# Leaf slots of their own for the first routed net, filled within the routing loop, and three of four solved systems scaled on GpSimd

## The chip, the cores and the metric

One core of a Trainium2 chip runs the whole program. The metric is the device time of one execution in microseconds (us), the median of several runs; a profiled execution of the same kernel gives the trace.

## The reference, cut to what matters

There are 16 sequences of 512 tokens with 256 features, in float32. Two layers follow each other; each has a gated attention part and a gated feed-forward part, with a layer norm ahead of each. Two pieces matter here.

The attention of the second layer is a delta rule in chunks. The kernel uses chunks of 16 tokens. Per sequence, head and chunk it needs the inverse of a unit lower triangular 16 by 16 matrix, and that inverse, multiplied by beta column by column, goes into a scan over the chunks:

```
T   = tril(Bi @ KiT, k=-1)
inv = inv(eyeC + T)
Ui  = inv @ (Vi - Bi @ W_t)
```

The feed-forward part of the second layer has three nets, q, k and v. In each, every token walks down a binary tree of 15 nodes to one of 16 leaves, and goes through the two small matrices of its own leaf. Softmax attention over the three results ends the layer:

```
for _ in range(DEPTH):
    score = einsum('nd,nd->n', xf, node_w[cur]) + node_b[cur]
    cur = 2 * cur + 1 + (score >= 0)
leaf = cur - N_NODES
hidden = relu(x @ w1[leaf] + b1[leaf]); out = hidden @ w2[leaf] + b2[leaf]
attn = softmax(q @ k.T * scale); result = attn @ v
```

## The kernel before

Every engine has its own program; semaphores order them. The queues are written out by hand, and an engine executes its instructions strictly in the order of its program, so a wait holds up all that stands behind it. The sequence of work has four stages.

**Stage A, four rounds of four sequences** (`Fori(0, ROUNDS)`, PE from L1603). All of the first layer and the attention of the second. Late in each round stands the part that the change touches. TensorE makes the chunk products row by row (`prods`, L1698 to L1716) from keys that GpSimd and ScalarE expand (`expand_keys`, L768; `expand_odd_keys`, L963), ScalarE reads them back (L982), GpSimd zeroes the buffer of the solution (L792), and VectorE solves the triangular systems, one row of the four after the other (L1355 to L1359): `start_solve` (two transposes, L1316, and a memset, L1322), 15 columns of a multiply and a subtract each (L1335, L1338), and `end_solve`, which scales by beta (two instructions, L1345) and transposes back (two instructions, L1350). Then follow the 32 steps of the scan, in which all engines hand over to each other.

GpSimd's order in this part is a loop over s (L779 to L792): the keys times beta of row s (`beta_keys`, L766), octets 2 and 3 of the keys of row s-1, octets 0 and 1 of row s (L775), then, once the products of row s-1 are done, the zeroing of its solution.

At the head of its program SyncE fills the slots in DRAM (`xin`) of the three nets with finite numbers, 2 MB at a time, each behind the last (L655 to L658), while stage A runs.

**Stage B, the routing loop**, four rounds of four sequences (PE from L1807). The layer norm, the scores of the nodes, the one-hot leaf of each token for all three nets (`ohb`), a running count of the tokens of each leaf (L1453), which GpSimd multiplies by the one-hot rows (L816), and from that, by small matmuls, the rank of each token within its leaf (`rank`, L1839, copied by ScalarE in L1078). ScalarE leaves the tokens themselves in `h_tok` (L1075).

After the loop a plan is made (L1457 to L1494): a leaf takes as many tiles of 128 slots as it fills, the leaves of a net lie behind each other, and the slot of a token is the start of its leaf plus its rank. Only when all tokens are counted are the starts known. Then GpSimd scatters the rows of `h_tok` to the slots with indirect DMAs of 128 rows of 1 KB each, 64 for q, then 64 for k, then 64 for v (L821 to L824).

**Stage C, the leaves**: 80 tiles for each net, 16 per pass of a loop (PE L1881 to L1900). SyncE loads groups of four tiles from the slots (`load_group`, L684, four groups in flight), TensorE turns a tile (L1860), multiplies by the first matrix of its leaf and then by the second, and ScalarE stores the results four tiles at a time (L1108). SyncE waits for all scatters of a net before it loads its first group (L688).

**Stage D**: GpSimd gathers the results back (L829), and softmax attention ends the kernel (PE from L1955).

## Time and profile before

| what | us |
|---|---|
| median of 3 runs | 3178.29 (3178.09 to 3180.07) |
| the profiled execution | 3178.64 |
| its span | 3176.7 |
| TensorE busy | 2544.9 |
| VectorE busy | 1801.9 |
| GpSimd busy | 1153.0 |

The span is the time from the first to the last instruction; the profiled execution's own time holds 1.9 us more. TensorE is the busiest engine, but its busy time is an average over stages with different limits, so what a change is worth is read from the stage that it touches.

### The profile page before, as it was taken

The page shows a single profiled execution, that of the slowest core. Times are in us where ns is not written, and L with a number is a line of the kernel's source. Part 1 is how long each engine was busy: PE and PEld are TensorE (multiplying, and loading weights), DVE is VectorE, ACT ScalarE, POOL GpSimd, SP SyncE. Part 2 cuts the span into 40 slices and gives each one's busy share as a digit, 9 for nine tenths or more (in the row PEclk, how much of TensorE's full clock was granted, in tenths as well). Part 3 has the DMA queues.
Part 4 walks back from the last instruction along what each step waited for, and adds up shares of the span by engine and source line. Part 5 has one row for each costly group of instructions (what it writes and reads, how often), then busy time and mean ns, then how long its engine had stood idle before and what let it go on. Part 6 is the DMA issues. An engine that isn't in the chain of part 4 may idle for free.

```text
span 3176.7 us, 134751 instructions
## 1 busy us (share of the span) xinstructions
PE 2544.9 (80%) x58488; PEld 1837.2 (58%) x58489; DVE 1801.9 (57%) x3888; ACT 1397.5 (44%) x3258; POOL 1153.0 (36%) x1781
## 2 busy tenths in 40 slices
PE   5988669798866879896688889568878249999998
PEld 4544668554456865445586544558745148885554
DVE  2366765436677543667755266685556236664444
ACT  2338345333843534375354436635433124443443
POOL 0244434023252412316242330724201577416662
PEclk9998566799956679995667999666688679999999
DMA  8600000200000020000001000000130369874442
GB/s 303 216 27 1 4 1 0 81 1 27 1 4 1 0 81 1 1 27 3 2 0 53 28 1 27 2 2 1 53 148 27 139 214 331 292 240 139 134 139 90
DMA packets 149076, 225.66 MB, mean 71 GB/s; under 512 B 11824, under 2 KB 124784, under 8 KB 148336
## 3 DMA queue, kind: packets, MB, share of 16 engines
q1 hardware_dynamic: 72816, 96.86, 9.3%
q10 hardware_dynamic: 57600, 75.51, 6.6%
q0 software_dynamic: 18432, 50.36, 4.8%
q8 instruction: 130, 2.13, 0.3%
q14 instruction: 98, 0.80, 0.1%
HBM read 109.44 MB, written 113.25 MB: 70 GB/s over the span
## 4 chain that ended last, share of the span: by engine, by line
PE 65%; DVE 15%; issue 7%; ACT 5%; POOL 5%; DMA 1%; SPq 1%; ACTq 0%; DVEq 0%; POOLq 0%
PE ps L1567 61%; DVE mem L1335 3%; DVE mem L1338 3%; POOL xin_slots_q L823 2%; PE ps L1860 2%; ACT mem L918 1%; POOL mem L758 1%; DVE mem L1345 1%; POOL mem L762 1%; PE ps L1910 1%; DVE mem L1316 1%; DVE mem L1226 1%; DVE mem L1350 1%; POOL mem_c L816 1%; SPq L651 1%
## 5 line engine op out<-in xcount | busy, mean ns | idle before, releaser
L1567 PE MATMUL ps<-mem 32*32 32x32 f32 (+4 forms) x50656 | 1352.2, 234 | 272.1 <-issue 126.5
L1567 PEld LDWEIGHTS ps<-mem 32*32 32x32 f32 (+1 forms) x50656 | 970.4, 143 | 644.1 <-issue 580.7
L1567 PE MATMUL ps<-mem_c 128*128 128x128 f32 (+4 forms) x2152 | 504.8, 374 | 28.6 <-POOL mem_c L816 15.1
L1567 PE MATMUL ps<-mem,mats 128*32 128x128 f32 (+4 forms) x2624 | 365.9, 369 | 145.3 <-DVE mem L1296 46.6
L796 POOL TENSOR_TENSOR mem<-mem,tabs 128x64 f32<-128x64 f32 x1024 | 268.8, 293 | 442.1 <-PE ps L1567 311.3
L1003 ACT ACTIVATE mem<-mem,tabs 128x64 f32<-128x64 f32 x1024 | 290.8, 339 | 314.1 <-PE ps L1567 236.4
L1567 PEld LDWEIGHTS ps<-mem,mats 128*128 128x128 f32 (+2 forms) x2624 | 279.0, 202 | 234.3 <-issue 77.3
L1567 PEld LDWEIGHTS ps<-mem_c 128*128 128x128 f32 (+2 forms) x2152 | 301.7, 193 | 145.1 <-issue 131.7
L1093 ACT ACTIVATE mem_c<-ps,mem_c 64x128 f32<-64x128 f32 x240 | 87.3, 364 | 228.4 <-PE ps L1567 199.5
L758 POOL TENSOR_TENSOR mem<-mem 128x1024 f32<-128x1024 f32 x48 | 111.6, 2365 | 199.2 <-ACT mem L918 199.2
L1860 PE MATMUL ps<-mats,mem_c 128*128 128x128 f32 x480 | 91.7, 274 | 91.0 <-DMA mem_c<-xin_slots_q 90.2
L1278 DVE SCALAR_TENSOR_TENSOR mem<-mem,scal 128x512 f32<-128x512 f32 x192 | 127.6, 746 | 59.2 <-ACT mem L932 59.2
L1504 DVE COPY mem_c<-ps 128x256 f32<-128x256 f32 x240 | 102.2, 426 | 94.1 <-PE ps L1567 94.1
L1498 DVE COPY mem_c<-ps 128x256 f32<-128x256 f32 x240 | 100.0, 417 | 90.5 <-PE ps L1860 90.5
L736 POOL TENSOR_TENSOR mem<-mem,derived 128x512 f32<-128x512 f32 x64 | 87.3, 1400 | 169.7 <-ACT mem L878 169.7
L1860 PEld LDWEIGHTS ps<-mats,mem_c 128*128 128x128 f32 x480 | 67.6, 141 | 115.3 <-issue 91.4
L982 ACT ACTIVATE mem<-ps 128x384 f32<-128x384 f32 x128 | 62.9, 491 | 152.6 <-PE ps L1567 152.5
L1397 DVE TENSOR_TENSOR mem<-mem,ps 128x64 f32<-128x64 f32 x256 | 56.8, 222 | 114.7 <-ACT mem L1009 114.7
L1235 DVE RECIPROCAL mem<-mem 128x256 f32<-128x256 f32 x16 | 26.4, 1710 | 164.5 <-ACT mem L893 164.5
L1381 DVE TENSOR_TENSOR mem<-mem,tabs 128x64 f32<-128x64 f32 x512 | 116.9, 286 | 0.0
L829 POOL DMA_INDIRECT mem_c<-yout_slots_v,mem_c x64 | 60.9, 952 | 141.3 <-DMA yout_slots_v<-mem_c 74.5
L1335 DVE TENSOR_TENSOR mem<-mem 128x60 f32<-128x60 f32 (+7 forms) x240 | 104.6, 436 | 9.4
(164 smaller groups left out, 3435.2 us busy)
## 6 DMA issues: line engine op xcount, KB each, us to landing
x_rows<-mem ACTq DMA_DIRECT2D x32, 512.0 KB, 3.1
mem_c<-x_rows SPq DMA_DIRECT2D x32, 512.0 KB, 4.2
mem<-in_x ACTq DMA_DIRECT2D x20, 512.0 KB, 6.7
xin_slots_q<-mats SPq DMA_DIRECT2D x5, 2048.0 KB, 7.5
xin_slots_k<-mats SPq DMA_DIRECT2D x5, 2048.0 KB, 7.5
xin_slots_v<-mats SPq DMA_DIRECT2D x5, 2048.0 KB, 7.5
mem_c<-xin_slots_q SPq DMA_DIRECT2D x20, 512.0 KB, 5.8
yout_slots_q<-mem_c ACTq DMA_DIRECT2D x20, 512.0 KB, 6.1
```

What stands on the lines that cost most here:

```text
L736: last = nc.gpsimd.tensor_tensor(halves(s, dst)[:, k], h[s][:, k, 0:T], keep.broadcast_to([P, T]), ALU.mult)
L758: nc.gpsimd.tensor_tensor(unit(s, VF), unit(s, VF), unit(s, TAP_UNIT[j]), ALU.add).then_inc(v_added.sem, 1)
L796: last = nc.gpsimd.tensor_tensor(slot_of(s, kind), each_head(by_chunk(s, src)[:, :, c], K2), own([P, K2]), ALU.mult)
L1003: last = nc.scalar.activation(slot(q, kind)[:, :, :, hh], chunk_of(q, src, c), ACT.Copy, scale=own_head[:, hh:hh + 1])
L1278: last = nc.vector.scalar_tensor_tensor(halves(s, dst)[:, k], padded_halves(s, u)[:, k, j:j + T], sc("conv", (m * K2 + k) * TAPS + j), hal ...
L1335: nc.vector.tensor_tensor(tmp, colj, rowj, ALU.mult).then_inc(solve_mul.sem, 1)
L1338: nc.vector.tensor_tensor(left, left, tmp, ALU.subtract).then_inc(solve_sub.sem, 1)
L1381: last = nc.vector.tensor_tensor(slot_of(s, "products"), each_head(by_chunk(s, QMASK)[:, :, c], K2), own_upto.unsqueeze(1).broadcast_to([P ...
L1498: nc.vector.tensor_copy(ht[i % 4], turn_slot(i)).then_inc(t_held.sem, 1)
L1504: nc.vector.tensor_copy(ys[i // GT][:, i % GT, :], ps[:, 6 + i % 2, 0:D]).then_inc(y_held.sem, 1)
L1567: return nc.tensor.matmul(dst, lhsT, rhs, start=start, stop=stop)
L1860: last = nc.tensor.transpose(turn_slot(i)[:, k * P:(k + 1) * P], xs[i // GT % XG][:, i % GT, k * P:(k + 1) * P], mat("ident"))
```

## The change

The first net, q, gets slots of its own: 64 tiles for each of its 16 leaves, so that the slot of a token is leaf times 8192 plus rank, and no count over all tokens is needed. The bases come from four small matmuls a row against the one-hot rows, behind the wait for the selected counts; VectorE adds them to the ranks; TensorE ends a round of the routing loop when those sums are done. GpSimd scatters the 16 tiles of a round at the end of that round, behind its four selects. The tensor of q's slots grows from 80 to 1024 tiles, and the fill from 5 to 64 pieces of 2 MB. In stage C SyncE reads the block numbers of four tiles from a table (`blocks`) and loads tile by tile; the groups of k and v are also loaded with four DMAs in place of one. The plan has three more small steps and one more matmul.

In the solve, GpSimd scales rows 0, 1 and 2, each behind a wait for the last subtract of that row; VectorE transposes such a row back within the next row's columns, behind column 7, and scales only row 3 itself.

```diff
+OWN_BLOCKS = LEAVES * TILES
+FILL_OWN = OWN_BLOCKS // BT
...
+        def scale_inverse(engine, s):
+            for g in range(K2):
+                bcol = unit(s, BETAP).rearrange("p (k j m e) -> p k m j e", k=K2, j=C, m=2)[:, g, :, :, 0]
+                last = engine.tensor_tensor(solve[s][:, :, 2 * g:2 * g + 2], solve[s][:, :, 2 * g:2 * g + 2],
+                                            bcol.unsqueeze(1).broadcast_to([P, C, 2, C]), ALU.mult)
+            return last
...
             for net in range(NETS):
-                for it in range(0, NB):
+                before, n = (FILL_OWN + (net - 1) * NB, NB) if net else (0, FILL_OWN)
+                for it in range(0, n):
                     sp.dma_start(xin_fill[net][it], filler).then_inc(filled.sem, 16)
-                    sp.wait_ge(filled.sem, it * 16 + 16 * (net * NB + 1))
+                    sp.wait_ge(filled.sem, it * 16 + 16 * (before + 1))
...
             def load_group(net, it, a):
-                sp.dma_start(xs[a], xin_groups[net][it, a]).then_inc(xs_loaded[a].sem, 16)
+                for t in range(GT):
+                    sp.dma_start(xs[a][:, t, :], xin_groups[net][it, a][:, t, :]).then_inc(xs_loaded[a].sem, 16)
+            def load_own_group(it, a):
+                where = nc.values_load_multi_w_load_instructions(blocks[:, bass.ds(it * BT + a * GT, GT)], engines=[mybir.EngineType.SP],
...
+                for t in range(GT):
+                    sp.dma_start(xs[a][:, t, :], own_blocks[where[t]]).then_inc(xs_loaded[a].sem, 16)
+            sp.wait_ge(planned.sem, 1)
+            sp.wait_ge(scattered[0].sem, 16 * TILES)
+            for a in range(XG):
+                load_own_group(0, a)
+            with sp.Fori(0, NB - 1) as it:
+                for a in range(XG):
+                    sp.wait_ge(t_turned.sem, t_turned.at(it, a * GT + GT - 1))
+                    load_own_group(it + 1, a)
...
                         nc.gpsimd.tensor_tensor(unit(s - 1, SOLVE), zeros(K2 * T), zeros(K2 * T), ALU.add).then_inc(solve_zero.sem, 1)
+                    if s >= 2:
+                        pool.wait_ge(solve_sub.sem, solve_sub.at(it, s - 2, C - 2))
+                        scale_inverse(nc.gpsimd, s - 2).then_inc(solve_scaled.sem, 1)
...
-            with pool.Fori(0, ROUNDS) as it:
+            pool.wait_ge(filled.sem, 16 * (FILL_OWN + (NETS - 1) * NB))
+            for it in range(ROUNDS):
                 for s in range(NS):
                     pool.wait_ge(counted.sem, counted.at(it, s))
                     nc.gpsimd.tensor_tensor(rows_b[s].sel, rows_b[s].count, ohb[:, tokens_of(it, s)], ALU.mult).then_inc(selected.sem, 1)
+                for s in range(NS):
+                    pool.wait_ge(tok_held.sem, tok_held.at(it, s))
+                    pool.wait_ge(own_slot_done.sem, own_slot_done.at(it, s))
+                    for t in range((it * NS + s) * TT, (it * NS + s + 1) * TT):
+                        nc.gpsimd.indirect_dma_start(out=xin[0][:, :], out_offset=bass.IndirectOffsetOnAxis(ap=own_slots[:, t:t + 1], axis=0),
+                                                     in_=h_tok[:, t, :], in_offset=None).then_inc(scattered[0].sem, 16)
             pool.wait_ge(planned.sem, 1)
-            pool.wait_ge(filled.sem, 16 * NBODY)
-            for net in range(NETS):
+            for net in range(1, NETS):
...
                 def end_solve(s):
-                    dve.wait_ge(solve_sub.sem, solve_sub.at(it, s, C - 2))
-                    for g in range(K2):
-                        bcol = unit(s, BETAP).rearrange("p (k j m e) -> p k m j e", k=K2, j=C, m=2)[:, g, :, :, 0]
-                        last = nc.vector.tensor_tensor(solve[s][:, :, 2 * g:2 * g + 2], solve[s][:, :, 2 * g:2 * g + 2],
-                                                       bcol.unsqueeze(1).broadcast_to([P, C, 2, C]), ALU.mult)
-                    last.then_inc(solve_scaled.sem, 1)
                     dve.wait_ge(solve_scaled.sem, solve_scaled.at(it, s))
...
                     for j in range(C - 1):
                         solve_column(s, j)
-                    end_solve(s)
+                        if s and j == 7:
+                            end_solve(s - 1)
+                dve.wait_ge(solve_sub.sem, solve_sub.at(it, NS - 1, C - 2))
+                dve.wait_ge(solve_scaled.sem, solve_scaled.at(it, NS - 2))
+                scale_inverse(nc.vector, NS - 1).then_inc(solve_scaled.sem, 1)
+                end_solve(NS - 1)
...
+            nc.vector.tensor_copy(own_base, rt("own_base", 1)).then_inc(plan.sem, 1)
...
+                for s in rows:
+                    dve.wait_ge(rank_held.sem, rank_held.at(it, s))
+                    row = (it * NS + s) * TT
+                    own_rank = rank[:, bass.ds(row * NETS, TT * NETS)].rearrange("p (t n) -> p t n", n=NETS)[:, :, 0]
+                    nc.vector.scalar_tensor_tensor(own_slots[:, bass.ds(row, TT)], own_rank, -1.0, bank(s, 0)[:, OWN_AT:OWN_AT + TT],
+                                                   ALU.add, ALU.add).then_inc(own_slot_done.sem, 1)
...
+            step(nc.vector.scalar_tensor_tensor(free, full, float(-TILES), rt("own_net", 1), ALU.add, ALU.mult))
...
+            step(nc.vector.tensor_tensor(block_f, ps[0:1, 6, BLOCK_AT:BLOCK_AT + SLOT_TILES], rt("tiles", SLOT_TILES)[0:1], ALU.add))
+            step(nc.vector.tensor_scalar(blocks, block_f, OWN_BLOCKS - 1.0, None, ALU.min))
...
                     for t in range(TT):
+                        mm(bank(s, 0)[:, OWN_AT + t:OWN_AT + t + 1], ohb[:, bass.ds((it * NS + s) * T + t * P, P)], own_base)
+                    for t in range(TT):
                         last = mm(bank(s, 0)[:, t * NETS:(t + 1) * NETS], rows_b[s].sel[:, t * P:(t + 1) * P], rt("net", NETS))
                     last.then_inc(rank_done.sem, 1)
-                pe.wait_ge(rank_held.sem, rank_held.at(it, NS - 1))
+                pe.wait_ge(own_slot_done.sem, own_slot_done.at(it, NS - 1))
...
+            mm(ps[0:1, 6, BLOCK_AT:BLOCK_AT + SLOT_TILES], leaf_tmp[:, 3:4], reached)
...
-                    pe.wait_ge(xs_loaded[i // GT % XG].sem, (it + i // BT) * 16 + 16)
+                    pe.wait_ge(xs_loaded[i // GT % XG].sem, (it + i // BT) * (16 * GT) + 16 * GT)
...
-        args.append([nc.dram_tensor(f"{name}_slots_{n}", (SLOT_TILES * P, D), F32, kind="Internal").ap() for n in nets])
+        tiles = [OWN_BLOCKS if name == "xin" and n == "q" else SLOT_TILES for n in nets]
+        args.append([nc.dram_tensor(f"{name}_slots_{n}", (k * P, D), F32, kind="Internal").ap() for n, k in zip(nets, tiles)])
```

## Rows read from the trace of the kernel before

**Rows 1.** The page, part 4: the chain that ended last, by line.

```profile
PE ps L1567 61%; DVE mem L1335 3%; DVE mem L1338 3%; POOL xin_slots_q L823 2%; PE ps L1860 2%; ACT mem L918 1%; POOL mem L758 1%; DVE mem L1345 1%; POOL mem L762 1%; PE ps L1910 1%; DVE mem L1316 1%; DVE mem L1226 1%; DVE mem L1350 1%; POOL mem_c L816 1%; SPq L651 1%
```

**Rows 2.** Timeline, end of stage B: start, us, engine, line, operation, [idle before <- releaser].

```profile
2494.74 1.17 POOL L823 DMA_INDIRECT xin_slots_q<-mem_c  x1 [13.36 <-DVE mem_c L1494]
...
2575.17 0.97 POOL L823 DMA_INDIRECT xin_slots_q<-mem_c  x1 [0.30 <-issue]
...
2577.58 40.98 SPq L685 DMA_DIRECT2D mem_c<-xin_slots_q  x12
...
2582.17 1.94 PE L1860 MATMUL ps<-mats,mem_c 128*128 128x128 f32 x8 [90.19 <-DMA mem_c<-xin_slots_q]
```

**Rows 3.** The chain of waits in order of time: where stage C ends.

```profile
2861.95 3.71 PE ps L1910 x32
```

**Rows 4.** Stage C: PE, PEld, DVE, ACT, POOL busy (x), PEclk, DMA share, GB/s.

```profile
2595.00:2680.00 85.00, 81.57 (x587) 73.19 (x585) 55.94 (x148) 41.26 (x146) 64.58 (x68) 1.00 0.97 330
```

**Rows 5.** Timeline, the last two rounds of the routing loop.

```profile
2439.46 3.55 PE L1567 MATMUL ps<-mem_c 96*128 96x3 f32 x16 [1.01 <-POOL mem_c L816]
...
2444.02 10.89 PE L1567 MATMUL ps<-mem_c,mats 128*128 128x512 f32 x64 [1.01 <-ACT mem_c L1078]
...
2474.05 7.33 POOL L816 TENSOR_TENSOR mem_c<-mem_c 96x512 f32<-96x512 f32 x4 [33.62 <-DVE mem_c L1453]
...
2484.09 0.18 ACT L1078 ACTIVATE mem_c<-ps 128x12 f32 x1 [1.53 <-PE ps L1567]
```

**Rows 6.** One load of table values into registers, ScalarE and TensorE; SyncE's loads of q's groups.

```profile
L1097 ACTq TENSOR_LOAD <-mem_c x16: 308/449/943, 2494.6 to 2845.0; - x16
...
L1878 PEldq TENSOR_LOAD <-mem_c x15: 998/1316/1854, 2585.6 to 2842.8; - x15
...
L685 SPq DMA_DIRECT2D mem_c<-xin_slots_q x20: 359/360/828, 2577.6 to 2655.3; - x20
```

**Rows 7.** Timeline of VectorE, the solves of the second round (each is one of 4).

```profile
912.00 1.98 DVE L1316 STREAM_TRANSPOSE mem<-mem 128x512 f32<-128x512 f32 x2 [13.14 <-ACT mem L982]
...
914.21 1.63 DVE L1335 TENSOR_TENSOR mem<-mem 128x60 f32<-128x60 f32 x1
...
928.04 2.36 DVE L1335 TENSOR_TENSOR mem<-mem 128x156 f32<-128x156 f32 x1
...
933.09 2.05 DVE L1345 TENSOR_TENSOR mem<-mem 128x512 f32<-128x512 f32 x2
...
956.71 1.89 DVE L1316 STREAM_TRANSPOSE mem<-mem 128x512 f32<-128x512 f32 x2
...
976.60 0.26 DVE L1335 TENSOR_TENSOR mem<-mem 128x60 f32<-128x60 f32 x1
...
988.13 2.02 DVE L1345 TENSOR_TENSOR mem<-mem 128x512 f32<-128x512 f32 x2
990.18 1.90 DVE L1350 STREAM_TRANSPOSE mem<-mem 128x512 f32<-128x512 f32 x2
```

**Rows 8.** Timeline of GpSimd over the same solves.

```profile
913.37 2.36 POOL L766 TENSOR_TENSOR mem<-mem 128x1024 f32<-128x1024 f32 x1
...
925.87 1.92 POOL L792 TENSOR_TENSOR mem<-scal 128x1024 f32<-128x1024 f32 x1 [7.39 <-PE ps L1567]
927.75 2.47 POOL L766 TENSOR_TENSOR mem<-mem 128x1024 f32<-128x1024 f32 x1
930.18 2.55 POOL L775 TENSOR_TENSOR mem<-mem,tabs 128x256 f32<-128x256 f32 x4
941.33 1.89 POOL L792 TENSOR_TENSOR mem<-scal 128x1024 f32<-128x1024 f32 x1 [8.60 <-PE ps L1567]
```

**Rows 9.** Two lines alone: ns min/median/max of one; the scaling before, GpSimd's nearest shape.

```profile
L1345 DVE TENSOR_TENSOR mem<-mem x32: 1030/1062/1479, 363.5 to 2121.8; 128x512 f32<-128x512 f32 x32
...
L736 POOL TENSOR_TENSOR mem<-mem,derived x64: 1036/1482/1489, 162.1 to 1885.5; 128x512 f32<-128x512 f32 x64
```

**Rows 10.** Timeline of SyncE's queue: the fill of the last net.

```profile
103.54 32.07 SPq L657 DMA_DIRECT2D xin_slots_v<-mats  x5
```

More of the change, by code:

```diff
@@ L91 @@
     TN += _n
-ROUTES = [("net", NETS), ("before", NETS * NETP), ("cuts", TILES), ("one", TILES), ("tiles", SLOT_TILES)]
+ROUTES = [("net", NETS), ("before", NETS * NETP), ("cuts", TILES), ("one", TILES), ("tiles", SLOT_TILES),
+          ("own_base", 1), ("own_net", 1)]
 RCOL, RN = {}, 0
@@ L300, in build @@
         rank_sum = take_c(TILES * NETS)
+        own_slots = take_c(TILES).bitcast(I32)
+        own_base = take_c(1)[0:NR, :].bitcast(BF16)[:, 0:1]
+        block_f = take_c(SLOT_TILES)[0:1, :]
+        blocks = take_c(SLOT_TILES)[0:1, :].bitcast(I32)
         wide_at = used[0]
@@ L640, in each_head @@
             return x.unsqueeze(2).broadcast_to([P, n, HQ, C])
+        solve = [unit(s, SOLVE).rearrange("p (i m j) -> p i m j", i=C, m=4) for s in range(NS)]
+        def scale_inverse(engine, s):
[4 more added lines that the diff above has]
+            return last
         def kd_octet(s, o, g):
@@ L684, in load_group @@
             def load_group(net, it, a):
-                sp.dma_start(xs[a], xin_groups[net][it, a]).then_inc(xs_loaded[a].sem, 16)
-            for net in range(NETS):
+                for t in range(GT):
+                    sp.dma_start(xs[a][:, t, :], xin_groups[net][it, a][:, t, :]).then_inc(xs_loaded[a].sem, 16)
+            def load_own_group(it, a):
+                where = nc.values_load_multi_w_load_instructions(blocks[:, bass.ds(it * BT + a * GT, GT)], engines=[mybir.EngineType.SP], min_val=0,
+                                                                 max_val=OWN_BLOCKS - 1, skip_runtime_bounds_check_because=CLAMPED)[1]
+                for t in range(GT):
[9 more added lines that the diff above has]
+            for net in range(1, NETS):
                 sp.wait_ge(scattered[net].sem, 16 * TILES)
-                if net == 0:
-                    for a in range(XG):
-                        load_group(0, 0, a)
-                before = net * NB - (1 if net else 0)
+                before = net * NB - 1
                 for it in range(before, (net + 1) * NB - 1):
@@ L816, in _ @@
                     nc.gpsimd.tensor_tensor(rows_b[s].sel, rows_b[s].count, ohb[:, tokens_of(it, s)], ALU.mult).then_inc(selected.sem, 1)
+                for s in range(NS):
[4 more added lines that the diff above has]
+                                                     in_=h_tok[:, t, :], in_offset=None).then_inc(scattered[0].sem, 16)
             pool.wait_ge(planned.sem, 1)
-            pool.wait_ge(filled.sem, 16 * NBODY)
-            for net in range(NETS):
+            for net in range(1, NETS):
                 for t in range(TILES):
@@ L1309, in _ @@
                 prb = [unit(s, PRB).rearrange("p (i m j) -> p i m j", i=C, m=4) for s in rows]
-                solve = [unit(s, SOLVE).rearrange("p (i m j) -> p i m j", i=C, m=4) for s in rows]
                 def start_solve(s):
@@ L1467, in _ @@
             end = leaf_tmp[:, 2:3]
+            free = leaf_tmp[:, 3:4]
             step(nc.vector.scalar_tensor_tensor(reached[:, 0:TILES], rt("cuts", TILES), rows_b[NS - 1].count[:, T - 1:T], rt("one", TILES), ALU.is_lt, ALU.mult,
@@ L1993, in constants @@
               "cuts": np.tile(np.arange(TILES) * P, (len(q), 1)), "one": np.ones((len(q), TILES)),
-              "tiles": np.tile(np.arange(SLOT_TILES), (len(q), 1))}
+              "tiles": np.tile(np.arange(SLOT_TILES), (len(q), 1)),
+              "own_base": np.where(q < LEAVES, q * TILES * P, 0)[:, None], "own_net": np.where(q < LEAVES, -1.0, 0.0)[:, None]}
     route = np.concatenate([np.asarray(routes[n], np.float32) for n, _ in ROUTES], axis=1)
```

10 lines of the change are left out of this document (7 added, 3 removed).

## The prediction

> **What bounds the kernel now.** I read the chain of waits first: by line, most of it is TensorE, but 2% is GpSimd's scatter of q (L823), and some 10% is VectorE in the solve (L1335, L1338, L1345, L1316, L1350) [rows 1]. Those are the two places that the change touches. Then the timeline at the end of stage B. GpSimd issues 64 scatters of q from 2494.74 to 2575.17, one each (2575.17 - 2494.74) / 63 = 1.277 us; SyncE loads the first group at 2577.58, 2.41 behind the start of the last scatter; TensorE turns the first tile at 2582.17, another 4.59 later, having been idle for 90.19 [rows 2]. Nothing else runs then, so what is saved there is saved in full, as long as stage C keeps its pace: (2861.95 - 2582.17) / 240 = 1.166 us for each tile [rows 2, 3], with TensorE busy 81.57 of 85 us, but the DMA engines at 0.97 [rows 4]. For the solve I read VectorE's and GpSimd's timelines side by side.
>
> **The change, part by part.**
>
> *Scatter of q.* Sixteen scatters stand behind the four selects of each round, at 1.277 each 20.4 us. The selects of the last round end at 2474.05 + 7.33 = 2481.38, and GpSimd had waited 33.62 ahead of them [rows 5], so in rounds 1 to 3 the scatters fit into that wait with 13 us to spare, and the selects queued behind them are not late. Those of the last round stay exposed: from 2481.38, the last starts 15 x 1.277 = 19.2 later, at 2500.5, and SyncE sees it at 2502.9. By then the plan (2494.7 today [rows 2]) is made even with three more small steps. Now SyncE must load four block numbers, between 0.31 and 1.85 us [rows 6]; I take 0.9, between the two medians 0.45 and 1.32. Then it issues four DMAs where it issued one: three more at 0.36 [rows 6] and a little between them, 1.4. The landing stays 4.59. First tile: 2502.9 + 0.9 + 1.4 + 4.6 = 2509.8, 72.4 us earlier.
>
> *What the routing loop pays.* Each row has four small matmuls ahead of its rank matmuls; the present ones of the last two rows take 3.55 with their wait [rows 5], so I put the new ones at 0.2 to 0.9, and take 0.4 a round (only the last row's lie on the path; those before hide behind GpSimd's next select). VectorE's sum of base and rank stands between ScalarE's copy (0.18 [rows 5]) and TensorE's next round: 0.3. VectorE's queue now holds the next round's copy of `mod` behind these sums; but its first real work waits for matmuls that start at 2444.02 at the earliest [rows 5], so they cover it. That is 0.7 x 4, and 0.4 for the copy of the bases ahead of the loop: 3.2 (from 1 to 6). The second weights (6 MB) are loaded just when the last 16 scatters run: 1 us more. Net of the scatter: **72.4 - 4.2 = 68 us** (64 to 72).
>
> *Stage C.* SyncE has 4 x 1.166 = 4.66 us for a group, and needs 0.9 + 4 x 0.45 = 2.7, at most 1.85 + 1.8 = 3.7; three groups are in flight ahead, so its time is hidden. GpSimd's scatters of k now start near 2505 and end 81.7 later, at 2587; SyncE wants k when 68 tiles of q are turned, at 2514 + 79 = 2593. Covered by 6 us, and v by more. Cost: nothing; if that cover is gone, TensorE waits at the border between two nets. Gathers and stage D move as a whole.
>
> *Fill.* 64 pieces in place of 5. One takes (32.07 - 0.36) / 4 = 7.9 us [rows 10]; counted from 103.54, where the last net's five begin today, the 74th lands at 103.54 + 63 x 7.9 + 7.5 = 609. SyncE has nothing else to do until stage A ends, and the second of its four rounds is still solving at 990 [rows 7], so the 470 us more on its queue hide there. Beside them run the first round's own transfers; they could cost from 0 to 10 us, and I take 0, because the first round's fills of today leave no wait in the chain.
>
> *Solve.* VectorE drops three scalings of 2.05 a round [rows 7]: 6.15. GpSimd takes them, two instructions each. No row has this operation there. GpSimd's same size, 128 x 512, takes from 1.04 to 1.48 [rows 9]; the upper bound is 2.36, an instruction of twice the elements [rows 8]. The nearest row is 1.48; since beta is read with a stride, I take 1.7, the middle of the ends. The question is whether VectorE can work meanwhile. The rows say: its subtracts and multiplies can't, its transposes can. The first column, 0.26 alone, takes 1.63 at 914.21 beside GpSimd's product at 913.37; another takes 2.36 at 928.04 beside the one of 2.47 at 927.75; and columns that last 988.13 - 976.60 = 11.5 in row 3 last 933.09 - 914.21 = 18.9 in row 0 [rows 7, 8]. But the transposes from 912.00 took their usual 1.98 [rows 7] with GpSimd working beside them. [...]
>
> GpSimd's scaling starts when a row's last subtract ends, and VectorE then transposes the next row for 914.21 - 912.00 = 2.21 [rows 7]. Of 3.4, 1.2 is left, during which VectorE stands still: 3.6 a round. Shifts among GpSimd's other instructions cost some 0.6. Gain: 6.15 - 3.6 - 0.6 = 1.95 a round, **8 us** in four. With 1.04 all is hidden: 5.5 a round, 22. With 2.36: 4.72 - 2.21 = 2.5, 7.5 in three rows, and the solve loses 2.0 a round, 8. [...]
>
> The new wait on GpSimd (for the last subtract of row s-2) has the next row's keys and octets queued behind it, and TensorE waits for those. Row 2's octets start at 930.18 today [rows 8]. Then row 0's columns end near 930 (those products no longer lie beside them), 3.4 for the scaling, 2.4 for the keys, 0.6 for an octet: 936.4, six late. Row 2's products are done at 941.33 [rows 8], so 947.5 at worst, and VectorE wants them at 956.71 today [rows 7], some 952 then. Covered by 4 us.
>
> **Sum**, against the profiled execution: 3178.64 - 68 - 8 = 3102.6; the median of the runs stands 0.35 lower: 3102.
>
> **Rivals.**
> *GpSimd's scaling is a loss.* At 2.0 or more an instruction the solve gives nothing or loses up to 8 (above): 3110 to 3118. For it: the 18.9 against 11.5. Against: the transposes that hide 2.21. Its place is between L1316 and the first L1335.
> *The scaling is free.* Near 1.04 an instruction the whole saving comes: 3084 to 3092. For it: the least of L736. Against: its median of 1.48.
> *The fill is in the way.* The first round's loads and stores share the DMA engines with it until 609: 10 to 25 us, 3112 to 3127. For it: they are busy then; against: today's fills.
> *Stage C becomes bound by its loads, and the kernel slower.* Four times as many DMAs in all three nets, on engines at 0.97 [rows 4]. It decides from 1.166 + 76 / 240 = 1.48 us a tile; at 1.6 it costs 0.434 x 240 = 104, hence 3206. Its place is TensorE's wait for the loads (L1860). Against it: the same bytes, in rows of 1 KB as before, and the 0.97 holds only while scatters run as well.
> *The change does not do what it says.* Were GpSimd late at its selects, or the slots known late, the 64 scatters would still end 80 us behind the loop: 3170 to 3180. Against: 13 us of room a round.
>
> **How the numbers follow.** Forecast (3093 to 3110) 0.60; scaling a loss 0.17; scaling free 0.12; fill 0.06; stage C slower 0.03; no effect 0.02. From 3086 to 3119 lie the forecast, nearly all of the first rival, most of the second and half of the third, with the 64 to 72 of the scatter; that is some 8 in 10. A measurement of this kernel can tell 0.2%, 6.4 us, from no change. All cases but two are faster by more: 0.96; half of the last within: 0.01; slower 0.03.
>
> **What would show it.** Right: L1860's longest wait falls from 90 to about 20; 16 scatters of q start behind each round's selects; the first tile stands some 76 us earlier; L1345 keeps two instructions a round on VectorE and two a row come on GpSimd of about 1.7; the first column behind a scaling is stretched by about 1.2. Wrong: an idle TensorE of over 30 at L1860, tiles slower than 1.2 in stage C, waits of `start_solve` for products, or a first round longer than the others by more than 4.

## The result and the profile after

The changed kernel takes 3143.3 us (median; 3135.21 to 3158.17) beside 3179.18 for the kernel before: a ratio of 0.9883 with a 95% interval of 0.9859 to 0.9907, so 1.2% faster. The forecast was 3102, in a range from 3086 to 3119. The direction was right; some 41 us of the gain are missing. The profiled execution of the changed kernel took 3158.17, the longest of its four, with a span of 3156.3 against 3176.7 before, so its stages add up to a smaller gain than the medians show. Lines moved with the edit: L1567 is now L1620, L1860 L1916, L1097 L1140, L1335 L1377, L823 L860 for q, and the scaling L1345 is L659.

End of stage B, by the timeline (start, duration, engine, line, operation):

```profile
2509.41 1.01 POOL L860 DMA_INDIRECT xin_slots_q<-mem_c  x1 [0.16 <-issue]
...
2528.59 0.97 POOL L860 DMA_INDIRECT xin_slots_q<-mem_c  x1 [0.30 <-issue]
...
2535.31 9.38 SPq L714 DMA_DIRECT2D mem_c<-xin_slots_q  x16
...
2540.09 1.94 PE L1916 MATMUL ps<-mats,mem_c 128*128 128x128 f32 x8 [19.40 <-DMA mem_c<-xin_slots_q]
```

This answers to [rows 2]. Sixteen scatters of q stand behind the last selects in place of 64, and TensorE waits 19.40 in place of 90.19. From stage B's first load of a row to the first transpose of a tile it is 264.4 us before and 196.8 after: 67.6 gained, where 68 were forecast. That part did what it says.

What the span lost elsewhere shows when it is cut at events that both kernels have (after minus before, in us): up to VectorE's first transposes of beta, which stand just ahead of the products, +4.1; round 1, from those to the next round's, +33.3; rounds 2 and 3 together -5.8; from there to stage B's first load -6.0; to the first transpose of a tile -67.6; stage C, first to last transpose, +21.8; the rest -0.1. Together that is -20.4, as the spans say. So two stretches grew that the forecast had at nothing: **round 1** and **stage C**. (Up to those first transposes, other kernels with the short fill take 296.8 and 297.1, so the +4.1 is no sign of the change.)

**Round 1.** Its bounds are VectorE's transposes of beta, before and then after:

```profile
293.68 2.03 DVE L1286 STREAM_TRANSPOSE mem<-mem 128x512 f32<-128x512 f32 x2 [14.09 <-PE ps L1567]
...
863.62 2.01 DVE L1286 STREAM_TRANSPOSE mem<-mem 128x512 f32<-128x512 f32 x2 [14.05 <-ACT mem L947]
```

```profile
297.78 3.02 DVE L1329 STREAM_TRANSPOSE mem<-mem 128x512 f32<-128x512 f32 x3 [14.71 <-PE ps L1620]
...
901.01 2.05 DVE L1329 STREAM_TRANSPOSE mem<-mem 128x512 f32<-128x512 f32 x2 [15.13 <-PE ps L1620]
```

The fill now runs until 655.9, beside the products, the solves and the scan of this round; before, it ended at 142.7. Of the 33.3, 18.8 lie between those transposes and the end of the solves, 2.1 in the scan and 12.3 behind it; in a second trace of the changed kernel (after_again, below) round 1 grew by 19.2: 13.0, 2.0 and 4.2. Windows over the same times, which hold the products and solves of round 1 (busy time of PE, PEld, DVE, ACT, POOL with counts, PEclk, DMA share, GB/s), before and then after:

```profile
293.00:447.00 154.00, 95.85 (x3775) 87.11 (x3775) 121.01 (x235) 63.96 (x152) 68.23 (x82) 0.62 0.01 3
```

```profile
293.00:447.00 154.00, 79.90 (x2368) 71.96 (x2368) 104.72 (x170) 55.12 (x111) 67.84 (x46) 0.59 0.75 250
```

The DMA engines were at 0.01 there and are at 0.75 now, and in the same 154 us TensorE does 2368 matmuls in place of 3775: the 2048 of the products, 32x48 each, last from 328.0 to 389.8 before and from 331.7 to 425.6 after, and what follows them comes later. How this happens is seen in TensorE's timeline within the products, before and then after:

```profile
352.82 2.77 PE L1567 MATMUL ps<-mem 32*32 32x48 f32 x125 [1.05 <-issue]
356.68 2.77 PE L1567 MATMUL ps<-mem 32*32 32x48 f32 x126 [1.08 <-issue]
```

```profile
364.54 2.78 PE L1620 MATMUL ps<-mem 32*32 32x48 f32 x126 [3.78 <-issue]
371.39 2.77 PE L1620 MATMUL ps<-mem 32*32 32x48 f32 x125 [4.07 <-issue]
375.25 2.77 PE L1620 MATMUL ps<-mem 32*32 32x48 f32 x126 [1.08 <-issue]
381.76 2.78 PE L1620 MATMUL ps<-mem 32*32 32x48 f32 x127 [3.74 <-issue]
```

TensorE runs some 126 matmuls, then waits for no semaphore ("issue"): about 1 us before, mostly near 4 after. The view of TensorE's waits over the products (total, times, longest), before and then after:

```profile
PE ps L1567 <- issue: 16.6, 15, 1.9
```

```profile
PE ps L1620 <- issue: 48.0, 16, 4.6
```

The view of the DMA queues over the same stretch (packets, MB, share of the engines; for an issue its count, size and time to landing), before and then after:

```profile
q8 instruction: 19, 0.31, 1.3%
```

```profile
q8 instruction: 18, 0.29, 1.1%
...
xin_slots_q<-mats SPq DMA_DIRECT2D x14, 2048.0 KB, 8.5
```

About one packet of 0.31 MB / 19 = 16 KB of instructions comes for each such wait. The reading is that TensorE waits for its next instructions, and that their packets come late beside the 2 MB pieces of the fill. The traces' records of single packets bear it out. Each of the 15 waits before and of the 16 after ends 1.2 to 1.7 us after such a packet has landed. The packets themselves take 0.9 to 1.5 us in both, so what changed is when they start: in the changed kernel 5 of the 16 started in the pause between two pieces, with none of the fill's packets under way, and these are the five waits of 1.1 to 1.4 us; the other 11 waits are 3.2 to 4.6.

**Stage C.** TensorE's transposes of the tiles (ns min/median/max of one; first and last start), before and then after, give its length, 274.7 and 296.5:

```profile
L1860 PE MATMUL ps<-mats,mem_c x480: 271/272/444, 2582.2 to 2856.9; 128*128 128x128 f32 x160
```

```profile
L1916 PE MATMUL ps<-mats,mem_c x480: 272/273/445, 2540.1 to 2836.6; 128*128 128x128 f32 x160
```

The register loads after (ns min/median/max of one; first and last start) of ScalarE, TensorE and SyncE:

```profile
L1140 ACTq TENSOR_LOAD <-mem_c x16: 472/2151/3359, 2523.8 to 2825.0; - x16
...
L1934 PEldq TENSOR_LOAD <-mem_c x15: 999/1373/3183, 2543.6 to 2822.7; - x15
...
L711 SPq TENSOR_LOAD <-mem_c x20: 300/461/734, 2534.6 to 2619.4; - x20
```

ScalarE's was 449 in the middle [rows 6], and is 2151. It stands at the start of each pass of 16 tiles, with the copies of the next leaves' weights behind it, and 12 of them now lie on the chain of waits, 9.1% of it over stage C, where before they were 0.2%. Three of them, from the chain in order of time (start, us, engine, line):

```profile
2563.82 3.36 ACTq L1140
2584.87 2.73 ACTq L1140
2605.29 3.02 ACTq L1140
```

1.7 us more, at 14 borders between passes, is 24: about the size of the loss. No edit touches that instruction.

### The profile page after: what moved, and what is told of

Its sections match the earlier page's. It is cut to its first block, busy times and chain, and to the rows that moved or that the text cites. A ratio compares the mean times of both kernels' runs of the same rounds, so it can differ in the third digit from the quotient of the medians.

```text
span 3156.3 us, 135454 instructions
## 1 busy us (share of the span) xinstructions
PE 2561.7 (81%) x58554; PEld 1846.4 (58%) x58555; DVE 1791.4 (57%) x3884; ACT 1397.4 (44%) x3258; POOL 1176.1 (37%) x1805
## 4 chain that ended last, share of the span: by engine, by line
PE 67%; DVE 16%; issue 7%; ACT 5%; ACTq 2%; POOL 1%; DMA 1%; SPq 1%; DVEq 0%; POOLq 0%
PE ps L1620 63%; DVE mem L1377 3%; DVE mem L1380 3%; PE ps L1916 1%; PE ps L1966 1%; ACTq L1140 1%; ACT mem L961 1%; DVE mem L1336 1%; DVE mem L1358 1%; DVE mem_c L1496 1%; DVE mem L1269 1%; DMA x_rows<-mem 1%; DVE mem L1386 1%; DVE mem L1329 1%; SPq L672 1%
## 5 line engine op out<-in xcount | busy, mean ns | idle before, releaser
L1620 PE MATMUL ps<-mem 32*32 32x32 f32 (+4 forms) x50656 | 1349.5, 234 | 284.8 <-issue 153.9
L1620 PEld LDWEIGHTS ps<-mem 32*32 32x32 f32 (+1 forms) x50656 | 968.8, 143 | 655.9 <-issue 592.4
L1620 PE MATMUL ps<-mem_c 128*128 128x128 f32 (+5 forms) x2218 | 513.9, 369 | 42.8 <-ACT mem_c L1131 15.5
L1620 PE MATMUL ps<-mem,mats 128*32 128x128 f32 (+4 forms) x2624 | 371.2, 371 | 149.7 <-DVE mem L1339 50.3
L1620 PEld LDWEIGHTS ps<-mem,mats 128*128 128x128 f32 (+2 forms) x2624 | 279.9, 203 | 242.8 <-issue 77.3
L1620 PEld LDWEIGHTS ps<-mem_c 128*128 128x128 f32 (+3 forms) x2218 | 307.8, 191 | 164.1 <-issue 138.1
L1278 DVE RECIPROCAL mem<-mem 128x256 f32<-128x256 f32 x16 | 26.3, 1709 | 165.2 <-ACT mem L936 165.2
L1377 DVE TENSOR_TENSOR mem<-mem 128x60 f32<-128x60 f32 (+7 forms) x240 | 108.8, 453 | 9.0
L1551 DVE COPY mem_c<-ps 128x256 f32<-128x256 f32 x240 | 99.8, 416 | 19.9 <-PE ps L1916 19.2
L1380 DVE TENSOR_TENSOR mem<-mem 128x60 f32<-128x60 f32 (+7 forms) x240 | 103.8, 433 | 8.2
L1916 PE MATMUL ps<-mats,mem_c 128*128 128x128 f32 x480 | 92.1, 275 | 20.0 <-DMA mem_c<-xin_slots_q 19.4
```

Source lines behind the costliest of these rows:

```text
L1377: nc.vector.tensor_tensor(tmp, colj, rowj, ALU.mult).then_inc(solve_mul.sem, 1)
L1380: nc.vector.tensor_tensor(left, left, tmp, ALU.subtract).then_inc(solve_sub.sem, 1)
L1551: nc.vector.tensor_copy(ht[i % 4], turn_slot(i)).then_inc(t_held.sem, 1)
L1620: return nc.tensor.matmul(dst, lhsT, rhs, start=start, stop=stop)
L1916: last = nc.tensor.transpose(turn_slot(i)[:, k * P:(k + 1) * P], xs[i // GT % XG][:, i % GT, k * P:(k + 1) * P], mat("ident"))
```

## The experiments

The first theory for stage C was that four times as many transfers from SyncE delay ScalarE's register load; for round 1, that the fill does it.

**e1_fill_paced.** In SyncE's loop of the fill:

```diff
+PAUSES = (26, 56)
...
                 for it in range(0, n):
+                    if before + it in PAUSES:
+                        sp.wait_ge(solve_back.sem, solve_back.at(PAUSES.index(before + it), NS - 1))
                     sp.dma_start(xin_fill[net][it], filler).then_inc(filled.sem, 16)
...
```

> The changed kernel with its 74 pieces of fill in three parts: 26 from the start, 30 more once the first round's last system is solved, 18 after the second round's. Theory (the fill, beside the first round's products, holds up TensorE's instructions): in the profile the products of round 1 go back from 161.5 us (285.98 to 447.52) to about 142, as in the kernel before, the waits of the products' matmuls for 'issue' from about 3.7 us each to 1 to 2, and some 20 to 30 us of the 31.7 by which round 1 grew are gone; the time is some 20 to 30 below that of the changed kernel, about 3115 to 3125 against its median of 3143, and varies less from run to run. Rival (round 1 is longer for another reason, the solves' new order or the places in memory): round 1 stays about 600 us, the time about 3143. Stage C, from the last q scatter's wait to its end, stays 301 to 302 either way.

Measured: 3126.42 (3122.63 to 3128.32) beside 3181.63, ratio to the kernel before 0.9833 [0.9804, 0.9862], so 17 to 19 below the changed kernel. From the first transposes of beta to the end of the solves round 1 takes 123.9 us, where the changed kernel took 149.5 and the kernel before 130.6. The waits of the products' matmuls are back where they were, with one piece of fill left, at the end of this stretch:

```profile
PE ps L1623 <- issue: 13.2, 12, 2.0
```

The fill is the cause of round 1's growth. A few us of it came back: the scans of rounds 1 and 2, beside which the second and third part ran, take 170.0 and 169.4 in place of 166.0 and 165.2. Why a scan takes longer there stays open, as hardly any packets of TensorE's instructions come in it (2 in the 166 us before).

**e2_kv_one_dma and e3_both.** k's and v's groups by one transfer again (TensorE's thresholds follow, and its loop is split in three for it), alone and with the paced fill:

```diff
             def load_group(net, it, a):
-                for t in range(GT):
-                    sp.dma_start(xs[a][:, t, :], xin_groups[net][it, a][:, t, :]).then_inc(xs_loaded[a].sem, 16)
+                sp.dma_start(xs[a], xin_groups[net][it, a]).then_inc(xs_loaded[a].sem, 16)
```

> The changed kernel with the k and v groups of four tiles loaded by one transfer each again, as in the kernel before; q keeps four a group. Theory (four times as many transfers from SP hold up ScalarE's register load, which comes right behind its own store, at each turn of the loop): the register load of the 10 passes of k and v goes back from 2.15 us to about 0.45, in q's passes it stays at 2 or more; stage C (first tile's transpose to the end of its part, 301.6 us in the changed kernel) gets 10 to 15 us shorter. Rival (the load is slow because of what is new elsewhere: the table's place, SP's own register loads, the other loops): it stays 2 us in all passes, and stage C about 300. Rival (the stage is now bound by its own loads, spread otherwise): the load's duration falls, but stage C stays about 300.

> Both edits together, paced fill and one transfer for a group of k and v. If both theories hold, they add up: 30 to 45 us below the changed kernel, about 3100 to 3112. If only the fill counts, about 3120; if only the transfers count, about 3130; if neither, 3143.

Measured: 3146.81, ratio 0.9909 [0.9876, 0.9941], and 3126.51, 0.9831 [0.9800, 0.9862]; the transfers give nothing by themselves and add nothing to the paced fill. In e2 the register load stays slow in the passes of k and v:

```profile
L1139 ACTq TENSOR_LOAD <-mem_c x16: 539/1752/2922, 2515.6 to 2812.4; - x16
```

Stage C is 292.5 in place of 296.5. So the theory of the transfers falls: some 4 us of stage C in the trace, and nothing in the time.

**e6_split_only, e8_tables_as_before, e9_tables_moved.** What else touches that load? The table `leaves4` lies in `mem_c` behind `route`, and `route` holds two columns more, since the change adds `own_base` and `own_net` to ROUTES. By the sizes of what is allocated ahead of it, ScalarE's first group of four values began at column 27712 of 4 bytes and now begins at 27714. So three kernels: the kernel before with four transfers a group; the changed kernel with the tables 14 columns further (8 + 56 = 64 bytes from their old place); the kernel before with them 2 columns further:

```diff
+        take_c(14)
         leaf_f = take_c(NETS * SLOT_TILES)[0:1, :]
```

(and `take_c(2)` in the kernel before). **after_again** is the changed kernel once more.

> The changed kernel once more, unaltered, so that it stands beside the others of this job: about 3143 (3135 to 3158), stage C (first to last transpose of a tile) 296 us, ScalarE's register load at 2.1 us in the middle.

> The kernel before with nothing changed but the loads of stage C: four transfers of a tile each, in all three nets, in place of one for the group. One transfer for k and v in the changed kernel gave back only about 4 us and left the register load at 1.1 to 2.3 us in their passes. Theory (the number of transfers is most of it, and q's passes matter as well): stage C grows from 274.7 to 290 or more, the register load from 0.45 to 2 us, the time by 15 to 20, to about 3196. Rival (another part of the change slows the register load, the place of its table in SBUF): stage C grows by no more than 6 us, the register load stays under 1 us, the time at most 3186.

> The changed kernel with 14 unused columns ahead of the leaf tables, so that the table that ScalarE and TensorE load registers from lies 64 bytes further than before the change, not 8, and begins at the same place within 64 bytes as in the kernel before. Theory (the load is slow for the table's place): the register load goes back to about 0.45 us, stage C from 296 to some 275 to 282, the time to some 3122 to 3128. Rival (it is slow for what runs beside it): 2 us, 296 and 3143 as in the changed kernel.

> The reverse on the kernel before: 2 unused columns ahead of the leaf tables move them by 8 bytes, as the change does. Theory of the place: the register load rises from 0.45 to about 2 us, stage C from 274.7 to 290 or more, the time by 15 to 20. Rival: all three as in the kernel before, 0.45, 275 and 3180.

Measured, beside 3181.86 for the kernel before: after_again 3145.09, ratio 0.9868 [0.9849, 0.9887]; e6 3185.28, 1.0002 [0.9992, 1.0012]; e8 3130.52, 0.9834 [0.9810, 0.9858]; e9 3197.21, 1.0050 [1.0034, 1.0067]. The register loads of e6, e8 (ScalarE, then SyncE) and e9, and the first and last transposes of stage C:

```profile
L1098 ACTq TENSOR_LOAD <-mem_c x16: 317/503/778, 2502.7 to 2860.2; - x16
...
L1861 PE MATMUL ps<-mats,mem_c x480: 271/272/447, 2591.2 to 2871.9; 128*128 128x128 f32 x160
```

```profile
L1141 ACTq TENSOR_LOAD <-mem_c x16: 331/560/1032, 2509.9 to 2794.6; - x16
...
L712 SPq TENSOR_LOAD <-mem_c x20: 945/1292/1765, 2521.3 to 2604.4; - x20
...
L1917 PE MATMUL ps<-mats,mem_c x480: 270/272/447, 2527.2 to 2806.4; 128*128 128x128 f32 x160
```

```profile
L1098 ACTq TENSOR_LOAD <-mem_c x16: 476/2034/2830, 2492.4 to 2859.7; - x16
...
L1861 PE MATMUL ps<-mats,mem_c x480: 270/273/447, 2579.8 to 2871.8; 128*128 128x128 f32 x160
```

Four transfers a group change the time by nothing that can be told, and leave the load at 0.5 (stage C was 280.7 in the profiled run, 6 above the kernel before, which the medians don't bear out). Two unused columns in the kernel before bring the load to 2.0, stage C to 292.0 and 15 us of time; taking the shift out of the changed kernel gives 15 back. SyncE's loads show it from the other side: e8 moved its block table by 14 columns too, from 28200 to 28214, and its load went from 0.46 to 1.29, while e8 as a whole still gained its 15.

**e7_fill_only.** The kernel before with the 15 pieces of fill written over again until 74 are done:

```diff
-            for net in range(NETS):
-                for it in range(0, NB):
+            for piece in range(PIECES):
+                net, it = divmod(piece % NBODY, NB)
...
```

> The kernel before with 74 pieces of fill in place of 15 (the same pieces written over again) and nothing else changed. Theory (the fill lengthens the first round, for the most part at its products): round 1 grows from 570 to 590 or more, the stretch from its first transposes to the end of its solves from 130.6 to 148 to 154, and the time from 3180 to 3197 to 3210. Rival (it takes the new scalings or scatters as well): all three stay within 4 us of the kernel before.

Measured: 3205.76 against 3182.78, ratio 1.0060 [1.0038, 1.0083]. Round 1 takes 588.9 in place of 569.9, and 143.7 to the end of its solves, both a little less than expected, and the waits are those of the changed kernel:

```profile
PE ps L1568 <- issue: 46.0, 17, 4.6
```

So the fill needs no other part of the change to cost this, 23 us.

**e10_paced_aligned and e11_pe_table_too.** The paced fill, and 2 columns ahead of the leaf tables and 2 ahead of the block table; then also a table for TensorE of its own:

```diff
+        leaves4_pe = take_c(PACKED)[0:1, :].bitcast(I32)
...
+            step(nc.vector.tensor_copy(leaves4_pe, leaves4))
...
-                return nc.values_load_multi_w_load_instructions(leaves4[:, bass.ds(at, n)], engines=[mybir.EngineType.PE], min_val=0, max_val=MOST,
+                return nc.values_load_multi_w_load_instructions(leaves4_pe[:, bass.ds(at, n)], engines=[mybir.EngineType.PE], min_val=0, max_val=MOST,
```

> The changed kernel with the fill in three parts, as in e1_fill_paced, and 2 unused columns ahead of the leaf tables and 2 ahead of the block table, so that what ScalarE and SyncE load registers from begins at a multiple of 16 bytes. Theory (a load of four values that straddles 16 bytes is slow, and this is all that the place does): ScalarE's register load 0.3 to 0.7 us, SyncE's 0.3 to 0.6, TensorE's 1.0 to 1.8 as ever (its table begins 4 bytes short of 16); stage C 275 to 281; the two gains add up, 18 and 15: about 3111 (3104 to 3116). Rival (64 bytes matter, or the places of the tiles that follow): the load stays near 2 us and the time is that of the paced fill alone, 3126.

> The same with a copy of the leaf table for TensorE that begins at a multiple of 16 bytes, made by one more step of the plan (about 0.2 us). Theory: TensorE's register load falls from 1.0 to 1.8 us to 0.3 to 0.7, and since TensorE waits behind it at the start of each pass, the 15 passes get some 5 to 12 us shorter: 3099 to 3106. Rival (only ScalarE's load gets shorter from it, or the time behind TensorE's is hidden): the load falls, the time stays at e10's within 3 us.

Measured, against 3182.78: e10 3111.92, 0.9772 [0.9743, 0.9801]; e11 3106.57, 0.9757 [0.9734, 0.9780]. The loads of ScalarE and TensorE and stage C in e10, then e11:

```profile
L1145 ACTq TENSOR_LOAD <-mem_c x16: 315/628/1172, 2500.1 to 2782.4; - x16
L1939 PEldq TENSOR_LOAD <-mem_c x15: 997/1497/1789, 2519.9 to 2780.1; - x15
...
L1921 PE MATMUL ps<-mats,mem_c x480: 272/273/445, 2516.4 to 2794.0; 128*128 128x128 f32 x160
```

```profile
L1146 ACTq TENSOR_LOAD <-mem_c x16: 307/484/817, 2496.9 to 2772.2; - x16
L1941 PEldq TENSOR_LOAD <-mem_c x15: 332/517/1027, 2516.0 to 2769.9; - x15
...
L1923 PE MATMUL ps<-mats,mem_c x480: 272/273/473, 2512.1 to 2783.6; 128*128 128x128 f32 x160
```

The two gains add up. From a multiple of 16 bytes the load took 0.63 on ScalarE (column 27716) and 0.51 on SyncE (28204); from a column that is none it took 2.15 on ScalarE (27714, the changed kernel), 1.29 on SyncE (28214, e8) and 1.50 on TensorE (27715, e10). (The tiles behind the tables moved too: the first begins at column 28280 in the changed kernel and 28284 in e10, alike within 16 bytes, and only the first kernel's load is slow, so it is not their place.) TensorE's load, which began at 27711 before the change and 27713 after it and was slow in both, falls to 0.52 with a table that begins at column 28284, and stage C from 277.6 to 271.4, below the 274.7 of the kernel before; e10 and e11 are 5 us apart by the medians, with intervals that overlap.

**e4_scale_undone and e12_order_only.** The changed kernel with all scalings on VectorE: GpSimd's part is left out in both; e4 has the order of before,

```diff
                     for j in range(C - 1):
                         solve_column(s, j)
-                        if s and j == 7:
-                            end_solve(s - 1)
...
+                    dve.wait_ge(solve_sub.sem, solve_sub.at(it, s, C - 2))
+                    scale_inverse(nc.vector, s).then_inc(solve_scaled.sem, 1)
+                    end_solve(s)
```

and e12 the new one:

```diff
                         if s and j == 7:
+                            dve.wait_ge(solve_sub.sem, solve_sub.at(it, s - 1, C - 2))
+                            scale_inverse(nc.vector, s - 1).then_inc(solve_scaled.sem, 1)
                             end_solve(s - 1)
```

> The changed kernel with all four scalings on VectorE again and each system's transposes right behind its own, as in the kernel before. Theory (the scaling on GpSimd is worth 1.95 us a round by the forecast, 3.3 by the trace's rounds 2 to 4): the rounds take 566.5 instead of 563.2 us, and the time is 8 to 13 us above the changed kernel's. Rival (the shorter rounds of the changed kernel come from elsewhere, or the scaling's gain is lost to the waits behind it): rounds stay at 563, time within 3 us of the changed kernel's.

> The changed kernel with all scalings on VectorE, but each system's scaling and transposes still behind the eighth column of the next one. Theory (the scaling's absence from VectorE is worth most, the order little): the stretch from the first transposes to the end of the solves in rounds 2 to 4 is 127.5 or more, near the 128.5 of e4_scale_undone, against 123 to 123.5 of the changed kernel; the time is 3150 to 3160. Rival (the order gives most of it, since the waits between subtract, scaling and transposes, and GpSimd's work beside, are what was saved): the stretch is 125 or less and the time 3140 to 3148.

Measured: 3157.50, ratio 0.9929 [0.9905, 0.9954], and 3162.27, 0.9931 [0.9914, 0.9947], so by the medians 12 to 19 above the changed kernel. From the first transposes of beta to the end of the solves, mean of rounds 2 to 4: before 128.9, e4 128.5, e12 128.6, the changed kernel 123.0 and (again) 123.5. The new order by itself gives nothing; the scaling's leaving VectorE gives 5.0 to 5.6 a round there. Of whole rounds less is left: rounds 2 and 3 average 564.4 in the four traces with the full early fill and three scalings on GpSimd (after, after_again, e2, e8), and 567.9 in the six with all on VectorE (before, e4, e6, e7, e9, e12), so 3.5 a round, 14 in four. Where the gain lies, the timelines of round 2 show, VectorE and GpSimd of the changed kernel, then VectorE of e12:

```profile
950.91 1.64 DVE L1377 TENSOR_TENSOR mem<-mem 128x60 f32<-128x60 f32 x1
...
966.50 1.98 DVE L1358 STREAM_TRANSPOSE mem<-mem 128x512 f32<-128x512 f32 x2
...
966.63 3.02 POOL L659 TENSOR_TENSOR mem<-mem 128x512 f32<-128x512 f32 x2 [1.75 <-DVE mem L1380]
...
968.70 1.06 DVE L1377 TENSOR_TENSOR mem<-mem 128x60 f32<-128x60 f32 x1
...
969.61 2.37 POOL L801 TENSOR_TENSOR mem<-mem 128x1024 f32<-128x1024 f32 x1
...
978.86 1.91 DVE L1386 STREAM_TRANSPOSE mem<-mem 128x512 f32<-128x512 f32 x2
...
1022.23 1.89 DVE L1386 STREAM_TRANSPOSE mem<-mem 128x512 f32<-128x512 f32 x2
```

```profile
947.63 1.63 DVE L1374 TENSOR_TENSOR mem<-mem 128x60 f32<-128x60 f32 x1
...
966.55 1.97 DVE L1355 STREAM_TRANSPOSE mem<-mem 128x512 f32<-128x512 f32 x2
...
968.74 0.26 DVE L1374 TENSOR_TENSOR mem<-mem 128x60 f32<-128x60 f32 x1
...
974.90 4.16 DVE L659 TENSOR_TENSOR mem<-mem 128x512 f32<-128x512 f32 x2
...
1024.66 1.90 DVE L1383 STREAM_TRANSPOSE mem<-mem 128x512 f32<-128x512 f32 x2
```

Row 0's columns take 966.50 - 950.91 = 15.6 us in place of 18.9: GpSimd now waits for their end, and its keys (L801) lie no longer beside them. But those keys now come behind the scaling, beside row 1's first eight columns, which take 978.86 - 968.70 = 10.2 in place of 974.90 - 968.74 = 6.2, so row 1 pays back what row 0 gained. In e12, in turn, row 0's two scalings take 4.16 on VectorE, with GpSimd's zeroing and an octet of keys beside them, where 2.05 is usual [rows 7]. From the end of row 0's columns to the last transposes it is 55.7 in place of 58.1; with row 0's 3.3 that is 5.7 in this round.

The two instructions of a scaling on GpSimd take 3.02 here; over all 24 the middle one takes 1.53:

```profile
L659 POOL TENSOR_TENSOR mem<-mem x24: 1511/1534/1555, 378.7 to 2130.8; 128x512 f32<-128x512 f32 x24
```

**e13_fill_after_scans.** e11 with the second and third part of the fill behind the scans:

```diff
-PAUSES = (26, 56)
+PAUSES = (26, 50)
...
-                        sp.wait_ge(solve_back.sem, solve_back.at(PAUSES.index(before + it), NS - 1))
+                        sp.wait_ge(out1_done.sem, out1_done.at(PAUSES.index(before + it), NS - 1))
```

> e11_pe_table_too with the second part of the fill (24 pieces) begun when the first round's scan is over and its last projection done, and the third part (24) at the same place of the second round, so that none runs beside products, solves or scans. Theory (what is left of the fill's cost is a slower scan beside it, 168 to 170 us in place of 165): the scans of rounds 1 and 2 take 164 to 166, and the time falls by 3 to 8, to 3099 to 3104. Rival (it costs as much there, since the round's own loads, stores and TensorE's instructions then come beside it): the stretch from a scan to the next round's products grows from 272 to 277 to 282 or more, and the time stays at 3104 to 3110 or rises.

Measured: 3095.23 (3090.37 to 3098.6), ratio 0.9724 [0.9708, 0.9740], the fastest of all. The scans of rounds 1 and 2 take 164.9 again, round 1 566.3 and round 2 568.2, beside 577.9 and 572.5 in e11. It fell by 11 against e11, more than the 3 to 8 expected, and every run of it is shorter than every run of e11. From the scan to the next round's transposes of beta it is 277.3 and 279.8; without a fill beside it that stretch took 271.1 to 277.8 in all traces, so whether some of the rival's cost is real can't be told. This stretch is one in which few packets of TensorE's instructions come: 10 in the 273 us of round 1 before, where the products have 16 in 62, and TensorE's waits for "issue" in it are 8.0 before and 10.2 in e13.

## Why the prediction was wrong

- **Scatter, -68: right.** 67.6 in the trace, in the way that was named: 16 scatters exposed, TensorE's wait near 20. That it came out within 0.4 is partly luck, as its small terms are off by a few us against each other: SyncE's first load stands 6.7 behind the last scatter's start, where 2.41 + 0.9 was taken, and the first transpose 4.8 behind that, where 1.4 + 4.6 was.
- **Fill, "from 0 to 10 us, and I take 0, because the first round's fills of today leave no wait in the chain": the first step that failed.** It costs 23 by itself (e7); pacing it gave 17 to 19 (e1), and a better place 11 more (e13 against e11), some 29 in the changed kernel. The reason given did not bear: the last five of today's fifteen pieces begin at 103.54 and take 32 us [rows 10], and all fifteen have landed by 142.7, long before the products of round 1, which start at 328.0. So the absence of waits today says nothing of a fill that lasts until 655.9 (609 was forecast). The trace before held a sign of what was to come: TensorE's waits for "issue" within those products, 16.6 us in 15, with the DMA engines at 0.01. The rival "the fill is in the way" came near the price, 10 to 25, with a chance of only 0.06; its reason was another, the round's own loads and stores, and beside the products and solves there are hardly any (0.01 before). The prediction's own sign of being wrong, a first round longer than the others by more than 4, showed: 603.2 beside 559.5 and 566.9. That the fill costs this is shown by e1, e7 and e13; that TensorE waits for its instructions, and that their packets start late beside the pieces, is read from the traces' packets; where on the way they are held up is not shown.
- **Stage C, "Cost: nothing": the second step that failed, though what it weighed was right.** SyncE's loads and its register loads are hidden (e6, and SyncE's 1.29 in e8, which gained its 15 all the same). The rival of a stage bound by its loads is out: TensorE waits for a load once, for 19.4. What was missed is no part of the sum at all: two columns added to a table ahead of `leaves4` moved it by 8 bytes, ScalarE's load of four values went from 0.45 to 2.15, and 15 us were lost (e8, e9). The edit stands in the code as two entries of ROUTES, and the prediction has no term for it.
- **Solve, -8: right in sign, too small.** 12 to 19 (e4, e12); 5.0 to 5.6 a round up to the end of the solves, where 1.95 was forecast. The scaling takes 1.53 an instruction, where 1.7 was taken, so the first column behind it takes 1.04 to 1.07 in rounds 2 to 4: stretched by 0.8 and not by 1.2, 2.4 a round and not 3.6. That leaves 6.15 - 2.4 = 3.75, and the 1.3 to 1.9 that came besides are put down, by the timelines, to where GpSimd's other instructions now fall; the prediction took off 0.6 for such shifts, so that term had the wrong sign. The prediction noted that GpSimd's products "no longer lie beside" row 0's columns, but counted neither that gain, 3.3 in round 2, nor that they then lie beside row 1's. The rival "the scaling is free" had 5.5 a round, near what the solves show, for another reason (an instruction near 1.04). The 1.7 was the author's estimate, the middle between the rows' 1.04 and 2.36 [rows 8, 9]; that the stride with which beta is read costs time is shown by no run, as each of them reads it with the same one. Beside row 1's transposes the scaling costs nothing in the trace: they take 1.98 beside it and 1.97 in e12 without it.

The sum with these sizes: -68 for the scatter, -16 for the solves, +15 for the tables' place, +29 for the fill, together -40, where the medians give -36 to -37. The 3 to 4 between them lie within the 12 to 19 of the solves.

## What to carry to other kernels

That an engine has nothing else to do does not make the work on its queue free (the fill cost 23 us in e7): look at what shares the DMA engines at that time, instructions among it, and put bulk writes where few instruction packets come (here behind the scans, one in 27 us, and not beside the products, one in 4). When an allocation grows, list what lies behind it and which small tables are read value by value there (8 bytes cost 15 us in e9). A stall in an instruction that no edit touches is best tried from both sides: give the old kernel the new place, and the new kernel the old one.

## What the runs showed of the hardware

How long a load of four 4-byte values into registers takes depended on where they begin (us, the middle one of 15 to 20). Columns of `mem_c` that are multiples of four: ScalarE 0.45 (27712), 0.56 (27728, e8), 0.63 (27716, e10); SyncE 0.46 (28200), 0.51 (28204, e10); TensorE 0.52 (28284, e11). Others: ScalarE 2.15 and 2.03 (27714, after and e9), SyncE 1.29 (28214, e8), TensorE 1.17 to 1.50 (27711; 27713, after and e9; 27715, e10). Four columns are 16 bytes, and 27716 shows that the old place within 64 bytes isn't needed. So in these runs a load of four values that did not begin at a multiple of 16 bytes within `mem_c` took 0.6 to 1.7 us longer in the middle. Why the place counts is not shown, nor why ScalarE loses more than the others by it.

Beside transfers that hold the DMA engines at 0.75, most of TensorE's waits within the products rose from about 1 to about 4 us for each 126 matmuls of 32x48, at hardly changed counts of instruction packets (19 and 18) and with packets that took no longer themselves. With the DMA engines at 0.01 those waits are there too, up to 1.9 us.
